# A transformer chain on one core: the job order of the last two layers' self-attention steps is rewritten

## The diff under test

The jobs of a self-attention step are put in another order: each M stands behind the SC of the same number, PV 3 of a step moves into the next step behind SC 0 and M 0, DEN stands directly ahead of PV 2, and V, QK, T and O come together at the end of the step. O follows in the step after its own rather than two steps later. The wait for T moves from the start of SC 0 to the fourth pair of its matmuls. On GpSimd the third addition follows ON (a new job, SUM). Layer norm parts stand one to a step; KV and G stand one to a step (steps 5 to 12 and 6 to 13), and all four U stand in steps 12 to 15. The matmuls, their number and their shapes are the same.

```diff
@@ -129,43 +129,46 @@
                 put(*job)
 
         put("SC", layer, s, 0)
-        if s >= 2:
-            put("O", layer, s - 2)
+        if nxt:
+            put("M", layer, s + 1, 0)
         if s:
+            put("PV", layer, s - 1, 3)
             put("TAKE", layer, s - 1)
         extra("start")
-        if nxt:
-            put("LO", layer, s + 1)
-            put("M", layer, s + 1, 0)
-        extra("gap0")
         put("SC", layer, s, 1)
-        put("PV", layer, s, 0)
         if nxt:
             put("M", layer, s + 1, 1)
-        extra("gap1")
         if s:
             put("DSUM", layer, s - 1)
+        put("PV", layer, s, 0)
+        extra("gap0")
         put("SC", layer, s, 2)
+        if nxt:
+            put("M", layer, s + 1, 2)
         put("PV", layer, s, 1)
+        extra("row")
+        put("SC", layer, s, 3)
+        if nxt:
+            put("M", layer, s + 1, 3)
+        if s:
+            put("DEN", layer, s - 1)
+            put("ON", layer, s - 1)
+        put("SUM", layer, s, 3)
+        put("PV", layer, s, 2)
+        extra("whole")
         if nxt:
             put("V", layer, s + 1)
-            put("M", layer, s + 1, 2)
-        extra("gap2")
-        put("SC", layer, s, 3)
-        if s:
-            put("DEN", layer, s - 1)
-        put("PV", layer, s, 2)
-        if nxt:
-            put("M", layer, s + 1, 3)
+        extra("gap1")
         if s + 2 < STEPS:
             put("QK", layer, s + 2)
+            put("HI", layer, s + 2)
         if nxt:
             put("T", layer, s + 1)
         if s + 2 < STEPS:
-            put("HI", layer, s + 2)
+            put("LO", layer, s + 2)
+        extra("gap2")
         if s:
-            put("ON", layer, s - 1)
-        put("PV", layer, s, 3)
+            put("O", layer, s - 1)
 
     def cross_step(layer, k):
 
@@ -399,42 +402,44 @@
     for layer in LAYERS:
         put("QK", layer, 1)
         put("HI", layer, 1)
+        put("LO", layer, 1)
         for s in range(STEPS):
             beside = {}
             if s == 0:
-                beside = {"gap1": [("LS", layer, 1, 1)]}
+                beside = {"start": [("LS", layer, 1, 1)]}
             if s == 1:
-                beside = {"start": [("LR", layer, 1, 1)], "gap2": [("LZ", layer, 1, 1)]}
+                beside = {"start": [("LR", layer, 1, 1)]}
+            if s == 2:
+                beside = {"start": [("LZ", layer, 1, 1)]}
             if s == 3:
-                beside = {"gap2": [("LNT", layer, 1, 1)]}
+                beside = {"whole": [("LNT", layer, 1, 1)]}
             if s == PAIRS + 1:
-                beside = {"gap0": [("XA", layer, 0)], "gap2": [("LS", layer, 2, 0)]}
-            if 10 <= s < 14:
-                p = 2 * s - 20
-                beside = {"gap0": [("KV", layer, p)], "gap1": [("G", layer, p), ("KV", layer, p + 1)],
-                          "gap2": [("G", layer, p + 1)]}
+                beside = {"start": [("XA", layer, 0), ("LS", layer, 2, 0)]}
             if s == PAIRS + 2:
                 beside["start"] = [("LR", layer, 2, 0)]
-            if s == 14:
-                beside = {"gap0": [("LZ", layer, 2, 0)], "gap1": [("U", layer, 0, 0)], "gap2": [("LNT", layer, 2, 0)]}
-            if s == 15:
-                beside = {"gap1": [("U", layer, 0, 1)]}
+            if s == PAIRS + 3:
+                beside["start"] = [("LZ", layer, 2, 0)]
+            if 5 <= s < 5 + PAIRS:
+                beside["gap1"] = [("KV", layer, s - 5)]
+            if 6 <= s < 6 + PAIRS:
+                beside["row"] = [("G", layer, s - 6)]
+            if s >= 12:
+                beside.setdefault("gap1", []).append(("U", layer, s % 2, (s - 12) // 2))
+            if s == 12:
+                beside["whole"] = [("LNT", layer, 2, 0)]
             self_step(layer, s, beside)
         for k in range(UNITS + 4):
             if k == UNITS:
                 put("F", layer, 0, 0)
             cross_step(layer, k)
             if k == 0:
+                put("PV", layer, STEPS - 1, 3)
                 put("TAKE", layer, STEPS - 1)
             if k == 1:
-                put("O", layer, STEPS - 2)
                 put("DSUM", layer, STEPS - 1)
             if k == 2:
-                put("U", layer, 1, 0)
                 put("DEN", layer, STEPS - 1)
                 put("ON", layer, STEPS - 1)
-            if k == 3:
-                put("U", layer, 1, 1)
             if k == 4:
                 put("O", layer, STEPS - 1)
                 put("XA", layer, 1)
@@ -923,7 +928,7 @@
                                    ALU.mult).then_inc(p_done, 1)
 
             for what, layer, i, u in deep.jobs:
-                if what == "SC":
+                if what == "SUM" or what == "SC" and u < QT - 1:
                     add_units(layer, i, u)
                 elif what == "LZ":
                     add_bias(layer, i, u)
@@ -1003,7 +1008,6 @@
 
             def score_pair(layer, s, u):
                 if u == 0:
-                    taken(deep.item("T", layer, s))
                     taken(deep.item("QK", layer, s))
                 if deep.st_use["SC", layer, s, u]:
                     pe.wait_ge(st2_taken, deep.st_use["SC", layer, s, u])
@@ -1011,6 +1015,8 @@
                     pe.wait_ge(work_free[2], deep.st_early)
                 keys = slice(u * P, (u + 1) * P)
                 for n in range(4):
+                    if n == 3 and u == 0:
+                        taken(deep.item("T", layer, s))
                     for h in range(2):
                         r = slice(h * HB, (h + 1) * HB)
                         left, right = ((hi2[r, s % 2, 1, keys], hi2[r, s % 2, 0, :]), (hi2[r, s % 2, 1, keys], lo2[r, s % 2, 0, :]),
```

## The computation

```python
h = _layernorm(x, ln1_g, ln1_b)
x = _attention(h, h, sa_wq, sa_wk, sa_wv, sa_wo, sa_bo) + x
h = _layernorm(x, ln2_g, ln2_b)
x = _attention(h, cond_emb, ca_wq, ca_wk, ca_wv, ca_wo, ca_bo) + x
h = _layernorm(x, ln3_g, ln3_b)
p = h @ ff_w1 + ff_b1
a, gate = (p[..., :D_FF], p[..., D_FF:])
h = a * jax.nn.gelu(gate, approximate=False) @ ff_w2 + ff_b2
return h + x
...
# _attention: softmax(q k^T * 64**-0.5) v per head, then @ wo + bo
```

## Baseline

| what | value |
| --- | --- |
| median of three runs | 1063.6 us (1060.16 to 1063.86) |
| the profiled execution's own time | 1061.07 us |
| its span in the trace | 1059.4 us |
| TensorE matmul busy | 913.3 us (86%) |
| VectorE busy | 665.9 us (63%) |
| ScalarE busy | 463.3 us (44%) |
| GpSimd busy | 371.4 us (35%) |
| mean granted TensorE clock | 0.95 of full speed |

### One profiled run, no edit

How to read it: one execution, slowest core, us unless ns; L and a number is a source line. 1 busy time by engine, 2 the same in 40 slices (tenths; PEclk the granted TensorE clock), 3 DMA queues, 4 the chain that set the end, 5 groups by cost and what they waited for, 6 DMA issues and landing times.

```text
span 1059.4 us, 13854 instructions
## 1 busy us (share of the span) xinstructions
PE 913.3 (86%) x5276; PEld 550.7 (52%) x5276; DVE 665.9 (63%) x1204; ACT 463.3 (44%) x629; POOL 371.4 (35%) x264
## 2 busy tenths in 40 slices
PE   5998987678758999999999887689999999998876
PEld 2555643344434455554454686454555544556854
DVE  6777765664772766667565596446666665556953
ACT  5554453444523444444544343134444445443431
POOL 2242210000010565555344442005665544544420
PEclk9999998899987999999999998889999999999989
DMA  6000001003002000000000050000000000000000
GB/s 214 15 17 20 14 7 34 1 8 115 0 1 70 1 1 1 1 1 1 1 1 1 1 149 1 1 1 1 1 1 2 1 1 1 1 2 1 1 1 20
DMA packets 14301, 18.73 MB, mean 18 GB/s; under 512 B 1851, under 2 KB 11164, under 8 KB 14108
## 3 DMA queue, kind: packets, MB, share of 16 engines
q1 hardware_dynamic: 14236, 17.85, 5.6%
HBM read 14.58 MB, written 0.52 MB: 14 GB/s over the span
## 4 chain that ended last, share of the span: by engine, by line
PE 65%; DVE 24%; ACT 5%; issue 5%; POOL 1%; DVEq 0%; POOLq 0%
PE st L1018 11%; PE oacc L1034 11%; PE work L975 5%; PE work L992 4%; DVE mneg L1724 3%; PE work L982 3%; PE work L1296 3%; PE oacc L1055 3%; PE oacc L1273 3%; DVE mneg L1669 2%; DVE peak L1603 2%; PE work L1306 2%; PE work L1086 2%; PE oacc L1285 2%; PE work L1139 2%
## 5 line engine op out<-in xcount | busy, mean ns | idle before, releaser
L1724 DVE TENSOR_REDUCE mneg<-work 128x2 f32<-128x1024 f32 x128 | 156.0, 1222 | 99.1 <-PE work L992 98.9
L1400 ACT ACTIVATE probs<-st 128x1024 f32<-128x1024 f32 x128 | 131.1, 1024 | 104.3 <-PE st L1018 104.2
L899 POOL TENSOR_TENSOR psum<-psum,probs 128x1024 f32<-128x1024 f32 x64 | 151.1, 2360 | 67.5 <-ACT probs L1400 64.2
L899 POOL TENSOR_TENSOR psum<-probs 128x1024 f32<-128x1024 f32 x32 | 76.0, 2376 | 201.6 <-ACT probs L1400 201.6
L1034 PE MATMUL oacc<-probs,v 128*64 128x512 f32 x512 | 139.7, 624 | 0.0
L910 POOL TENSOR_TENSOR x_res<-x_res,rows 128x512 f32<-128x512 f32 x20 | 25.8, 1288 | 191.6 <-DVE z L1565 185.3
L1720 DVE TENSOR_TENSOR lo<-work,hi 128x1024 fp32r<-128x1024 f32 x32 | 39.2, 1225 | 72.1 <-ACT hi L1469 71.9
L992 PE MATMUL work<-hi 64*128 64x512 f32 x256 | 65.0, 503 | 6.4 <-DVE lo L1720 4.7
L1669 DVE TENSOR_REDUCE mneg<-work 128x8 f32<-128x616 f32 (+4 forms) x55 | 50.9, 943 | 30.9 <-PE work L1209 20.2
L975 PE MATMUL work<-hT,wa 128*128 128x512 f32 x128 | 63.6, 619 | 1.2 <-DVE rden L1594 0.9
L1018 PE MATMUL st<-hi 64*128 64x512 f32 x256 | 58.9, 454 | 4.0 <-ACT probs L1400 3.7
(11 more groups left out here) (226 smaller groups left out, 1899.9 us busy)
## 6 DMA issues: line engine op xcount, KB each, us to landing
kp<-k SPq DMA_DIRECT2D x32, 64.0 KB, 2.0
wa<-wts_in SPq DMA_DIRECT2D x2, 832.0 KB, 6.4
wb<-wts_in SPq DMA_DIRECT2D x1, 1344.0 KB, 11.6
rows<-rows_in SPq DMA_DIRECT2D x1, 896.0 KB, 6.7
w_l3m<-wts_in SPq DMA_DIRECT2D x1, 768.0 KB, 4.4
w_l2m<-wts_in SPq DMA_DIRECT2D x1, 768.0 KB, 4.2
ks<-k SPq DMA_DIRECT2D x32, 19.5 KB, 1.8
x_res<-x_in SPq DMA_DIRECT2D x2, 256.0 KB, 4.0
```

The costliest lines, as they stand in the source:

```text
L899: pool.tensor_tensor(total, one, probs2[:, u], ALU.add).then_inc(pair_added, 1)
L1400: act.activation(probs2[:, u], st[:, :, :], ACT.Exp, scale=HB ** -0.5).then_inc(st2_taken, 1)
L1724: dve.tensor_reduce(mneg[:, u, 0:HB + 1:HB], w[:, :, :], AX.X, ALU.max, negate=True).then_inc(work_free[it.slot], 1)
```

## A guess before measuring

TensorE was taken to bound the kernel where the change acts, so sparing its time pays only while other engines keep up. The terms 3 + 8 - 18 gave about 7 us faster, 1057 us, range 1042 to 1070.

## Measured

The edit hardly moved the run time (+0.33%).

The changed kernel took 1066.59 us, median of 16 runs (1062.58 to 1069.84), against 1063.1 us for the kernel before in as many; the ratio is 1.0033 with a 95% interval of 1.0021 to 1.0045. So it is slower, by 3.5 us, where 7 us faster was forecast. The profiled execution took 1068.59 us, its span is 1066.9 us, 7.5 us more than before.

A forecast was written before the change was run, and what follows sets the result against it.

The forecast's parts named there:

- 3 us more in the steps: Self-attention steps of both layers: waits given back against tiling changes spared, about 3 us more, besides the moved U.
- 8 us more for four U: Steps 12 to 15: the four U moved there add 2 us each, 8 us in all.
- 18 us less at the starts of the two cross-attentions: Cross-attention starts: taking two U and one O out saves at most 8 us a layer, taken as 16 to 18 for both.
- three or four changes of tiling fewer save 0.4 us: Each step: twelve or thirteen tiling changes become nine, at about 0.1 us each, about 0.4 us less, 13 us over 32 steps.
- 0.8 us given back in each plain step: Plain step: TensorE waits about 0.6 us for M 2's reduction, 0.1 to 0.2 at V, a little at M 0.
- Steps with KV and G: Steps now holding one KV and one G instead of two each: waits shrink, so these steps were taken as even.
- The norm parts: VectorE's order: norm parts ahead of M 1 and DSUM could cost each of 32 steps 0.5 us more, 16 us in all.
- the likeliest case: Whole kernel: 3 + 8 - 18, about 7 us faster, 1057 us; chance 0.47 for faster by over 0.5%.
- the sentence on the other side: Strongest contrary case: VectorE falls behind in most steps, 16 us more, 1073 us; chance 0.24 for slower by over 0.5%.

## Looking back

### Why the prediction was wrong

The main cause of the measured outcome is one job in four steps: the root of a layer norm (twelve small VectorE operations in a chain), which the new order puts between VectorE's reductions of M 0 and M 1 (the first two of the four score tiles whose maxima the next step needs) in steps 1 and 10 of each layer. With that job moved ahead of M 0 and nothing else altered, the kernel took 1047.05 us, 1.4% less than the kernel before, where the changed kernel takes 1066.59, 0.3% more. In the traces the four steps fall from 21.4 us each to 15.5 and 16.2 us, 22.3 us together, the whole difference between the spans of 1066.9 and 1044.6 us.

The mechanism has three links, each seen in the trace. First, the root's last operation, 0.16 us long, starts 0.08 us after one of GpSimd's additions and is held until that ends, 2.31 us; in all four steps it takes 2.31 to 2.33 us. With one Newton round of three left out, so that the root ends 0.34 us before the addition, the kernel took 1045.11 us: of the 2.74 us by which M 1's reduction then starts earlier, the shorter chain accounts for 0.6 and the collision for the rest. The Trainium skill, "SBUF — State Buffer", section "SBUF: two separate sides", says that a VectorE operation with two SBUF inputs and a GpSimd operation that reads SBUF exclude one another for the whole instruction. The trace agrees: the held operation reads two SBUF operands, while the transpose of DSUM (VectorE's sums for the softmax denominators), with one, keeps its 1.23 us beside an addition. One operand alone does not make an operation safe, though: in the kernel before, the root's first operation, a TENSOR_SCALAR that reads one, took 0.89 us instead of 0.16, until the addition beside it ended. Second, VectorE works in order, and the new order has M 1, DSUM and M 2 behind the root, while TensorE's next jobs wait for the buffers that these reductions free: 3.04 us idle at DEN (the denominators' matmuls) in step 1; in step 10 the wait is split, 1.35 us at G (a job for the cross-attention) and 1.98 us at M 3. Third, after the idle stretch of step 1 the granted clock is 0.62 over the 8.34 us that end the step; with the root moved ahead of M 0 it is 1.00 there, and the same jobs take 5.27 us. That costs about as much again as the wait.

The prediction added up 3 us more in the steps, 8 us more for four U (value jobs of the cross-attention) that the change moves into the steps, and 18 us less at the starts of the two cross-attentions. By the traces, steps 0 to 14 of both layers, which take in the four U, went from 480.1 to 491.7 us: 11.6 us more, where 11 were forecast. That agreement is luck. The root's 22.3 us, which the sum left out, hide that with the root moved these steps take 469.4 us, 10.8 less than before. From the start of step 15 on, 5.4 us were saved in both layers, not 18. The other 1.3 us of the 7.5 by which the span grew lie ahead of the first step, where nothing was changed.

The prediction's steps, one by one:

- TensorE bounds the plain step, and three or four changes of tiling fewer save 0.4 us: right as a mechanism. A pair in the same tiling starts 0.23 to 0.24 us after the one before, the first after a change takes about 0.34. The Trainium skill, "TensorEngine Tiling (Array Packing)", section "Key Properties", says that changing the mode drains TensorE. The 0.1 us fit that; no run here shows the drain by itself.
- 0.8 us given back in each plain step because DSUM stands ahead of M 2 on VectorE: right in kind, too large. A plain step takes 14.28 us, not 14.7. DEN's wait was taken as 0.6 us a step; outside the root's steps the waits of DEN for a maximum come to 0.15 us in the whole of layer 2, those of V (the value projection) to 1.2 us. What is given back stands at M 0, which waits for LO (VectorE's low part of the queries and keys): from SC 0 to SC 1 (the scores of the first and second key tile) it takes 2.64 us, from SC 1 to SC 2 2.36. With DSUM moved ahead of M 0 the plain steps stay at 14.27 us.
- Steps with KV and G (jobs for the cross-attention) even: they gained. Two KV and two G in one step cost 18.43 us against 14.33 for a plain one, 2.05 us for each pair of a KV and a G; one pair in a step costs 15.83 against 14.28, 1.55 us.
- 16 to 18 us saved at the start of the two cross-attentions, against 8 us for the moved U: the term that was over-sized. From the start of step 15 of layer 2, which holds one U in both kernels, to the first scores of layer 3 it took 129.3 us before and 127.0 after; from the start of step 15 of layer 3 to the end 113.5 and 110.4. That is 5.4 us saved. With two of the four U put back, the kernel was 2 to 3 us slower, but its single trace 1.4 us shorter. The first removed U of layer 2 stood behind an array that had been idle for 3.59 us and took 3.61 us where the second took 1.99; now what comes next is slow in its place. The chain of waits of the changed kernel shows it (L1609 and L1612 are VectorE's maxima and its subtraction of them):

```profile
593.72 1.98 PE work L1092 x16
...
606.43 0.68 DVE peak L1609
607.13 0.81 DVE e L1612
607.99 3.45 PE work L1109 x12
```

U (L1092) now takes 1.98 us at the end of the last step, and behind VectorE's `e` the next scores (L1109) take 3.45 us, where the same twelve matmuls took about 2 us when they stood behind U.
- The norm parts: the step that failed. The sum left them out, at nothing, of the likeliest case. They stood only in the sentence on the other side, spread as 0.5 us over all 32 steps, 16 us. The direction and the engine were right; in fact it is 5 to 6 us in each of four steps, because the operation meets GpSimd and the clock falls.

Not settled is how often the collision happens. It is there in all four steps of both traces that have the root in this place, the changed kernel's and that of the run with two U put back. But the changed kernel's 16 runs spread over 7 us, and by the medians moving the root is worth 19.5 us, by the two traces 22.3.

### What to carry to other kernels

When an order is tightened around the bounding engine, go through the steps that carry extra work by themselves: the plain step was fine here (14.28 us), and two steps in sixteen took 21.4 us, 7 and 5.5 us more than their like without a root. Put a chain of small VectorE operations where VectorE waits for something, and where no GpSimd operation on SBUF can start inside it: moving it by one VectorE job was worth 1.7%. Look at the granted clock behind a long wait of TensorE: here a wait of 3.04 us was followed by some 3 us lost at the lower clock.

### What the runs showed of the hardware that was not expected

A VectorE operation of 0.16 us took 2.31 us, the whole of a GpSimd addition that had started 0.08 us earlier; M's reductions, which read PSUM, kept 1.23 us beside such additions. An idle stretch of TensorE of 3.04 us was followed by a granted clock of 0.62 over the next 8.34 us, and two of 1.35 and 1.98 us, with 1.46 us of work between them, by 0.66 over 9.14 us, while waits of 0.52 and 0.68 us at DEN were followed by a granted clock of 1.00.
